# Two-operand marks and means, scatter semaphores by parity, and two result buffers in a sorted-token block

**Trace summary.** One profiled execution on the slowest core, in us unless ns is written; L12 is line 12 of the kernel. 1 busy time (PEld: TensorE's weight loads), 2 busy tenths in 40 slices (PEclk: granted clock), 3 DMA queues, 4 the chain that ended last, 5 costly groups with the idle time before them and its releaser, 6 DMA issues.

```text
span 650.3 us, 11314 instructions
## 1 busy us (share of the span) xinstructions
PE 531.1 (82%) x2948; PEld 392.9 (60%) x2948; DVE 442.9 (68%) x1043; ACT 374.4 (58%) x898; POOL 292.4 (45%) x332
## 2 busy tenths in 40 slices
PE   6989999987398786777877782099999999999970
PEld 4545445455277665656666562078888888888850
DVE  3878888411458887888889876057777777777751
ACT  6567877731345445443455432078788787887850
POOL 7444564410024777775766766202234234234242
PEclk9999999999669999999999986589999999999995
DMA  7678687449633555567545452435455455465330
GB/s 200 191 244 264 215 250 229 146 151 300 234 125 89 161 148 150 153 175 197 153 140 166 128 133 86 133 108 181 160 172 197 149 184 190 143 198 190 119 115 24
DMA packets 92032, 108.80 MB, mean 167 GB/s; under 512 B 6256, under 2 KB 75264, under 8 KB 91872
## 3 DMA queue, kind: packets, MB, share of 16 engines
q1 hardware_dynamic: 81056, 84.52, 43.9%
q0 software_dynamic: 6272, 17.08, 7.1%
q10 hardware_dynamic: 4672, 6.82, 3.0%
HBM read 64.74 MB, written 25.76 MB: 139 GB/s over the span
## 4 chain that ended last, share of the span: by engine, by line
PE 51%; DVE 13%; POOL 11%; issue 10%; DMA 8%; ACT 5%; SPq 1%; POOLq 0%; DVEq 0%; ACTq 0%
PE bank L1200 15%; PE bank L1300 14%; PE bank L1133 10%; POOL roots L1062 5%; PE bank L1123 5%; DMA sorted_rows<-rows,pos 3%; DMA convolved<-stage 3%; ACT cent L623 2%; DVE marks L889 2%; PE bank L1158 2%; PE bank L1115 1%; POOL roots L1055 1%; POOL l3g L1080 1%; DVE zT_lo L841 1%; DVE stats L858 1%
## 5 line engine op out<-in xcount | busy, mean ns | idle before, releaser
L1091 POOL DMA_INDIRECT out<-o_rows,dst x68 | 71.7, 1054 | 158.4 <-DVE dst L971 142.2
L947 DVE TENSOR_TENSOR hid_lo<-hid,hid_hi 128x512 fp32r<-128x512 f32 x136 | 94.0, 691 | 56.7 <-ACT hid_hi L657 29.4
L1133 PE MATMUL bank<-hT,win_taps 128*128 128x512 f32 (+2 forms) x192 | 87.3, 591 | 0.0
L1073 POOL DMA_INDIRECT sorted_rows<-rows,pos x64 | 66.9, 1046 | 30.9 <-issue 26.4
L612 ACT ACTIVATE mlp<-bank 112x512 f32<-112x512 f32 x48 | 28.8, 599 | 85.1 <-PE bank L1200 85.1
L1133 PEld LDWEIGHTS bank<-hT,win_taps 128*128 128x128 f32 x192 | 35.2, 190 | 38.2 <-issue 35.3
L1200 PE MATMUL bank<-h2T_hi,pick_up 128*128 128x512 f32 x136 | 56.1, 413 | 0.0
L1200 PE MATMUL bank<-zT_hi,w_hi 128*112 128x512 f32 x96 | 41.1, 428 | 17.1 <-issue 13.9
L1300 PE MATMUL bank<-hid_hi,pick_down 128*128 128x512 f32 x136 | 53.6, 397 | 0.2 <-DVE hid_lo L947 0.2
L1217 PE MATMUL bank<-l3g,mlp 112*128 112x128 f32 x384 | 50.6, 283 | 0.6 <-DVE mlp L848 0.6
L1217 PEld LDWEIGHTS bank<-l3g,mlp 112*128 112x128 f32 x384 | 46.5, 196 | 3.2 <-DVE mlp L848 1.4
(11 more groups left out here) (169 smaller groups left out, 1343.3 us busy)
## 6 DMA issues: line engine op xcount, KB each, us to landing
pick_up<-w_both SPq DMA_DIRECT2D x17, 514.0 KB
rows<-sorted_rows SPq DMA_DIRECT2D x17, 514.0 KB
pick_down<-w_both SPq DMA_DIRECT2D x17, 514.0 KB, 3.0
toep_middle<-filter SPq DMA_DIRECT2D x8, 1024.0 KB, 7.7
toep_front<-filter SPq DMA_DIRECT2D x6, 1024.0 KB, 6.9
rows<-sorted_rows SPq DMA_DIRECT2D x17, 256.0 KB, 3.4
gate_rows<-stage ACTq DMA_DIRECT2D x16, 256.0 KB, 4.2
convolved<-stage SPq DMA_DIRECT2D x16, 256.0 KB, 5.0
```

The lines of the kernel that those rows point to most:

```text
L947: dve.tensor_tensor(ring(hid_lo, k), ring(hid, k), ring(hid_hi, k).bitcast(F32), ALU.subtract).then_inc(S["hid_lo_s"], 1)
L1073: pool.indirect_dma_start(sorted_dram.ap(), bass.IndirectOffsetOnAxis(ap=pos[q % 2][:, j:j + 1], axis=0), rows[q][:, j * ROW:(j + 1) * ROW ...
L1091: pool.indirect_dma_start(out, bass.IndirectOffsetOnAxis(ap=dst[:, j:j + 1], axis=0), o_rows[:, j * P:(j + 1) * P], None).then_inc(stored[ ...
L1133: i = pe.matmul(by_sequence(dst[:, :])[:, :, lag:], win_taps[:, at:at + P], by_sequence(h[:, :])[:, :, 0:length - lag], start=lag == 0, st ...
```

**Old kernel.**

| what | before |
|---|---|
| median of 3 runs | 652.28 us |
| profiled execution: time, span | 652.11 us, 650.3 us |
| PE busy | 531.1 us (82%) |
| DVE busy | 442.9 us (68%) |
| ACT busy | 374.4 us (58%) |
| POOL busy | 292.4 us (45%) |
| PE busy, 300 to 350 us | 37.20 us of 50 |
| PE busy, 500 to 560 us | 60.00 us of 60 |

**Task.**

```python
h = _layernorm(x) * (1 + ca) + sa
x = x + ga * _L0_attn_ref(h, ...)        # convolution mixer, then gated MLP
h = _layernorm(x) * (1 + cb) + sb
x = x + gb * _L0_ffn_ref(h, ...)
# _L0_ffn_ref:
top1 = argmax(softmax(xf @ gate_w.T))    # one of two experts for each token
routing = expert[top1](xf)               # relu(xf @ w1 + b1) @ w2 + b2
shared = relu(xf @ sw1 + sb1) @ sw2 + sb2
return routing + shared
```

**Modification.** Marks and negated means, each a `tensor_scalar` before, are written with a second tensor operand of ones or minus ones. The four scatters of a group count on one semaphore for each parity of the group, and GpSimd no longer waits, ahead of its scatters, for those of the group before. In the expert part `o_rows` and `dst` are doubled; gain and result of the tile before come one chunk sooner; `place` is unrolled by parity.

```diff
+        dst = [sb(f"dst{i}", [P, TILES], U32) for i in range(2)]
+        minus = sb("minus", [P, TILES])
+        o_rows = [sb(f"o_rows{i}", [P, GT]) for i in range(2)]
-        sorted_out, stored = ([sem(f"{n}{j}") for j in range(TILES)] for n in ("sorted_out", "stored"))
+        sorted_out, stored = ([sem(f"{n}{i}") for i in range(2)] for n in ("sorted_out", "stored"))
+        ALL = 16 * TILES
...
+        def loaded_all(g, parity):
+            return g * (ALL // 2) + (ALL // 2 if parity else ALL)
...
-                    dve.tensor_scalar(e, score[:, :], 0.0, None, ALU.is_gt).then_inc(S["marks_s"], 1)
+                    dve.scalar_tensor_tensor(e, score[:, :], 0.0, ones[:, 0:TILES], ALU.is_gt, ALU.mult).then_inc(S["marks_s"], 1)
...
-                    dve.tensor_scalar(negm[:, :], mv[:, :].rearrange("p (j k) -> p j k", k=2)[:, :, 0], -1.0, None, ALU.mult).then_inc(S["mvar2"], 1)
+                    dve.tensor_tensor(negm[:, :], mv[:, :].rearrange("p (j k) -> p j k", k=2)[:, :, 0], minus[:, :], ALU.mult).then_inc(S["mvar2"], 1)
...
-                        for j in range(TILES):
-                            dve.wait_ge(sorted_out[j], 16 * (s - 5))
+                        dve.wait_ge(sorted_out[q % 2], loaded_all(s - 6, q % 2))
...
             def gain(t, parity):
                 dve.wait_ge(S["trO"], t + 1)
                 dve.wait_ge(rest_sem[parity], loaded(t, parity, 16))
-                if not (isinstance(t, int) and t == 0):
-                    for j in range(TILES):
-                        dve.wait_ge(stored[j], 16 * t)
+                if not (isinstance(t, int) and t < 2):
+                    dve.wait_ge(stored[parity], loaded_all(t - 2, parity))
...
+            GAIN_AT = 5
...
-                    if prev and k == 6:
+                    if prev and k == GAIN_AT:
                         gain(t - 1, 1 - parity)
-                if prev:
-                    result(t - 1, 1 - parity)
+                    if prev and k == GAIN_AT + 1:
+                        result(t - 1, 1 - parity)
...
                 if has(s, 4, loop):
-                    if has(s, 5, loop):
-                        for j in range(TILES):
-                            hold(pool, sorted_out[j], 16 * (s - 4))
                     pool.wait_ge(gb_in[q], s * 8 - 8 * q)
                     hold(pool, "pos_s", s - 3)
                     for j in range(TILES):
...
-            def place(t):
-                pool.wait_ge(S["dst_s"], t + 1)
-                hold(pool, "out_s", t + 1)
+            def place(t, parity):
+                pool.wait_ge(S["out_s"], t + 1)
+                hold(pool, "dst_s", t + 1)
```

More of the change, by code:

```diff
@@ L126, in adaln_block @@
         flags, far = (sb(n, [P, STEPS]) for n in ("flags", "far"))
-        dst = sb("dst", [P, TILES], U32)
+        dst = [sb(f"dst{i}", [P, TILES], U32) for i in range(2)]
+        minus = sb("minus", [P, TILES])
         other, tile_at = (sb(n, [1, STEPS], I32) for n in ("other", "tile_at"))
@@ L181, in adaln_block @@
         pick = [sb(f"pick_{n}", [P, EXPERT], F32R) for n in ("up", "down")]
-        ffoT, o_rows = (sb(n, [P, GT]) for n in ("ffoT", "o_rows"))
+        ffoT = sb("ffoT", [P, GT])
+        o_rows = [sb(f"o_rows{i}", [P, GT]) for i in range(2)]
         rest_in = [rows[i][:, 0:TILES * (ROW - P)] for i in range(2)]
@@ L330, in experts @@
         def experts(engine, step):
-            step(0, 0, False, True)
-            step(1, 1, True, True)
-            with engine.Fori(1, STEPS // 2) as h:
+            for t in range(4):
+                step(t, t % 2, t > 0, True)
+            with engine.Fori(2, STEPS // 2) as h:
                 step(h * 2, 0, True, True)
@@ L469, in step @@
                     if s >= 2 + ROW_SETS:
-                        for j in range(TILES):
-                            sp.wait_ge(sorted_out[j], 16 * (s - 1 - ROW_SETS))
+                        sp.wait_ge(sorted_out[s % 2], ALL * ((s - 2 - ROW_SETS) // 2 + 1))
                     load_gb(s - 2, (s - 2) % ROW_SETS)
@@ L478, in _ @@
                 step(s)
-            for j in range(TILES):
-                sp.wait_ge(sorted_out[j], 16 * NG)
+            for i in range(2):
+                sp.wait_ge(sorted_out[i], ALL * NG // 2)
             sp.wait_ge(S["table_s"], 2)
@@ L531, in _ @@
             part(STEPS - 1, 0, False, True)
-            for j in range(TILES):
-                sp.wait_ge(stored[j], 16 * STEPS)
+            for i in range(2):
+                sp.wait_ge(stored[i], ALL * ((STEPS + 1 - i) // 2))
         @block.scalar
@@ L760, in sorting_constants @@
                 dve.memset(ones[:, :], 1.0)
+                dve.memset(minus[:, :], -1.0)
                 dve.memset(marks[:, :], 0.0)
@@ L878, in step @@
                     if has(s, 7, loop):
-                        for j in range(TILES):
-                            dve.wait_ge(sorted_out[j], 16 * (s - 6))
+                        dve.wait_ge(sorted_out[1 - q % 2], loaded_all(s - 7, 1 - q % 2))
                     dve.wait_ge(S["gay_s"], s - 2)
@@ L951, in low_of_input @@
                 low_part(h2T[parity], bank[1], "h2T_lo")
-            o3 = o_rows[:, :].rearrange("p (j c) -> p j c", c=P)
+            o3 = [t[:, :].rearrange("p (j c) -> p j c", c=P) for t in o_rows]
             def gain(t, parity):
@@ L957, in gain @@
                 dve.wait_ge(rest_sem[parity], loaded(t, parity, 16))
-                if not (isinstance(t, int) and t == 0):
-                    for j in range(TILES):
-                        dve.wait_ge(stored[j], 16 * t)
-                dve.tensor_tensor(o3, bank[0][:, :].rearrange("p (j c) -> p j c", c=P), row_part(rest_in[parity], ROW - P, GB - P, GB), ALU.mult).then_inc(S["gain_s"], 1)
+                if not (isinstance(t, int) and t < 2):
+                    dve.wait_ge(stored[parity], loaded_all(t - 2, parity))
+                dve.tensor_tensor(o3[parity], bank[0][:, :].rearrange("p (j c) -> p j c", c=P), row_part(rest_in[parity], ROW - P, GB - P, GB), ALU.mult).then_inc(S["gain_s"], 1)
             def result(t, parity):
@@ L966, in result @@
                 dve.tensor_scalar(away[:, :], token, far[:, ds(t, 1)], None, ALU.subtract).then_inc(S["away_s"], 1)
-                dve.tensor_tensor(o3, o3, row_part(rest_in[parity], ROW - P, 0, P), ALU.add).then_inc(S["out_s"], 1)
+                dve.tensor_tensor(o3[parity], o3[parity], row_part(rest_in[parity], ROW - P, 0, P), ALU.add).then_inc(S["out_s"], 1)
                 dve.wait_ge(S["away_s"], t + 1)
@@ L970, in result @@
                 dve.wait_ge(S["far_s"], t + 1)
-                dve.tensor_tensor(dst[:, :], away[:, :], spare[:, :], ALU.min).then_inc(S["dst_s"], 1)
+                dve.tensor_tensor(dst[parity][:, :], away[:, :], spare[:, :], ALU.min).then_inc(S["dst_s"], 1)
+            GAIN_AT = 5
             def part(t, parity, prev, more):
@@ L1073, in step @@
                         pool.indirect_dma_start(sorted_dram.ap(), bass.IndirectOffsetOnAxis(ap=pos[q % 2][:, j:j + 1], axis=0),
-                                                rows[q][:, j * ROW:(j + 1) * ROW], None).then_inc(sorted_out[j], 16)
+                                                rows[q][:, j * ROW:(j + 1) * ROW], None).then_inc(sorted_out[q % 2], 16)
                 if has(s, 1, loop):
@@ L1085, in _ @@
             mixer(pool, step, 8)
-            def place(t):
-                pool.wait_ge(S["dst_s"], t + 1)
-                hold(pool, "out_s", t + 1)
+            def place(t, parity):
+                pool.wait_ge(S["out_s"], t + 1)
+                hold(pool, "dst_s", t + 1)
                 for j in range(TILES):
[L1091 to L1096, removed]
+                    pool.indirect_dma_start(out, bass.IndirectOffsetOnAxis(ap=dst[parity][:, j:j + 1], axis=0),
+                                            o_rows[parity][:, j * P:(j + 1) * P], None).then_inc(stored[parity], 16)
+            place(0, 0)
+            with pool.Fori(0, STEPS // 2) as h:
+                place(h * 2 + 1, 1)
+                place(h * 2 + 2, 0)
         @block.tensor
```

**Forecast.** The prediction saw no engine full in the mixer steps, bound by a loop through marks, GpSimd's roots and ScalarE's centring, and TensorE always busy in the expert part. Gains 21 + 3 + 5 = 29 us gave 623 us, range 612 to 637.

**After the run.** Run time went down by 1.2%.

The changed kernel takes 645.15 us (median of 4 runs, 643.35 to 645.17), the kernel before 652.34 us in 4 runs: ratio 0.9882, 95% interval 0.9853 to 0.991. That is 7 us faster where 29 were forecast. The profiled execution has a span of 643.3 us (before 650.3).

What follows compares the result with a forecast made beforehand.

Steps and rivals of the forecast that it cites:

- the largest term of the forecast: Mixer steps: two-operand marks take about 0.16 us, gaining 1.5 us in each of 14 steps, 21 us in all.
- a wait of the one-operand form for GpSimd: Mixer steps: marks' 2046 ns median, ending with GpSimd's l3g, read as a wait that the two-operand form would avoid.
- The comparison of medians: Mixer steps: one-operand marks have a median of 2046 ns, the two-operand form beside them, of the same size, 163 ns.
- the last gain no longer waiting for stores: End of the expert part: with a second buffer the last gain needs only the last transposes; 5 us gained.
- the earlier gain cost nothing there: Expert part: the earlier place of gain and result stays hidden behind TensorE, which is busy all the time.
- the scatters no longer waiting for those of the group before: End of the mixer steps: GpSimd's wait held the last scatter up for 3.01 us; 3 us gained.
- The strongest way to the other side: Two-operand marks wait just the same, and earlier gain delays hid_lo 0.6 us in each of 16 tiles: 654 us.

**Why the prediction was wrong.**

**The main cause.** The marks were rewritten to stop waiting for GpSimd, and they wait as before: the one-operand form had a median of 2046 ns, the two-operand form has 2047 ns. With the two-operand forms put alone into the kernel before, the time was 653.28 us against 651.82 us (ratio 1.001, 0.9991 to 1.003). So the largest term of the forecast, 21 us in the mixer steps, was worth nothing. All that the change gained, 7 us, comes from the end of the mixer steps and the end of the expert part (8.2 us in the trace, of which 1.2 are lost elsewhere).

**The step that failed.** The forecast read "a wait of the one-operand form for GpSimd" and took it that a two-operand form runs in 0.16 us beside GpSimd. It is not enough to change the form: in these runs an instruction of VectorE with two inputs in SBUF waits while GpSimd multiplies out l3g (its product of the MLP's last weights and the gains), and so does the one-operand form of marks on SBUF; one that takes its input, or one of its two, from PSUM doesn't. One step of the changed kernel shows an instruction of two inputs with one in PSUM and one with both in SBUF (timeline; the l3g row stands for two instructions of about 1 us each):

```profile
209.97 1.98 POOL L1083 TENSOR_TENSOR l3g<-l_sb,ga_rows 112x384 f32<-112x384 f32 x2 [5.05 <-PE bank L1221]
210.27 0.67 DVE L848 TENSOR_TENSOR zT_lo<-bank,zT_hi 128x512 fp32r<-128x512 f32 x1
210.86 0.15 DVE L895 SCALAR_TENSOR_TENSOR marks<-score,ones 128x4 bf16<-128x4 f32 x1
211.17 0.80 DVE L897 SCALAR_TENSOR_TENSOR back<-marks,from_end 128x4 f32<-128x4 bf16 x1 [0.16 <-DVE marks L895]
211.89 0.15 DVE L898 SCALAR_TENSOR_TENSOR rows<-marks,cst 128x4 f32<-128x4 bf16 x1
```

zT_lo (the low part of the transposed input of the MLP), with one input in PSUM, takes its usual 0.67 us inside l3g. Marks get in here close to where one l3g ends and the next begins (about 210.96); in most steps they don't, and the traces don't tell why. Back (the instruction behind marks), 128x4 elements with two inputs in SBUF, takes 0.80 us, until l3g ends at 211.95. The Trainium skill, page "SBUF — State Buffer", section "Who interferes with whom", states that VectorE's second SBUF input comes through a read interface shared with GpSimd, so that an instruction with two SBUF inputs contends with a GpSimd instruction that reads SBUF, and one with at most one SBUF input outside the two-port modes does not; the trace agrees (0.80 us for back beside l3g, 0.67 us for zT_lo in it).

**It could have been read.** The comparison of medians, 2046 ns for marks and 163 ns for back, compared two instructions in different places: back ran after marks, when l3g was over, and had nothing to wait for. Its maximum in the trace of the kernel before was already 760 ns, from the one step in which marks got through while l3g was running. A median says what an instruction costs where it stands, not what its form costs.

**The size was nearly right, for more than marks.** The forecast gave 1.5 us a step, 21 us in all, if marks were freed. With the score and the row's mark in PSUM, so that marks, back and the row's number each read at most one input in SBUF, a mixer step went from 13.51 to 12.12 us, 16.7 us over 12 steps, and the kernel took 626.46 us (ratio 0.9588). With marks alone reading PSUM, marks took 151 ns, back took over the wait with a median of 1323 ns, and the kernel took 638.97 us: to free one instruction of a row hands the wait to the next. With all three freed it moved once more, to the negated means, which in some steps took up to 0.63 us instead of 0.16. Why the one-operand marks waited on a single input in SBUF, while an instruction of statistics with a single input in SBUF took its usual 0.49 us beside l3g, no run here separates.

**The end of the expert part.** 5 us were forecast for the last gain no longer waiting for stores; with the result buffers alone the kernel took 647.77 us against 651.82 us, and in the trace of the changed kernel the stretch from the last up matmuls (the first of the expert part's two products) to the end fell by 4.83 us. In the middle TensorE stayed busy all the time (166.00 us of 166 from 440 us on), so the earlier gain cost nothing there, as forecast. In the last tile it did cost something: the time from the end of the last up matmul to the end of the last transposes was 5.18 us instead of 4.69, and TensorE stood idle 0.65 us instead of 0.20 before its last down matmuls, for a hid_lo that now comes behind the earlier result.

**The end of the mixer steps.** 3 us were forecast for the scatters no longer waiting for those of the group before; from GpSimd's last nmr (its small product before the centring) to the last landing the trace shows 3.38 us less, and what the changed kernel has over the one with the buffers alone is 3.1 us, an estimate, as the scatter waits were not changed alone. So far both terms stand. The strongest way to the other side had two halves, marks that wait just the same and an earlier gain that costs 0.6 us a tile. The first came true; the second didn't, and the kernel ended 7 us faster.

**What to carry to other kernels.**

When a VectorE instruction of a few elements takes microseconds and ends with a GpSimd instruction, ask where its inputs lie before you change its form: here it waited 2.05 us with one operand in SBUF and with two, and with its input in PSUM it took 0.15 us. Look at the whole row of instructions that falls beside the GpSimd instruction, since the wait moves to the first that is left with it. And compare forms only where they stand in the same place: the maximum of a short instruction tells more of what can hold it up than its median.

**What the runs showed beside this.**

The wait seems to go the other way too. GpSimd's power for the roots takes 1.67 us in some steps and 2.35 us in others, and the difference is as long as one VectorE instruction, xg (0.68 us), with two inputs in SBUF. Two steps of the kernel before, GpSimd's rows and VectorE's, from their timelines:

```profile
254.84 1.67 POOL L1062 TENSOR_TENSOR roots<-roots,half 128x8 f32<-128x8 f32 x1 [0.15 <-POOL roots L1055]
...
308.91 2.35 POOL L1062 TENSOR_TENSOR roots<-roots,half 128x8 f32<-128x8 f32 x1 [0.15 <-POOL roots L1055]
```

```profile
253.95 0.68 DVE L905 TENSOR_TENSOR xg<-res,ga_rows 128x512 f32<-128x512 f32 x1
...
309.04 0.68 DVE L905 TENSOR_TENSOR xg<-res,ga_rows 128x512 f32<-128x512 f32 x1
```

Where xg was over before the power began (254.63 against 254.84) it took 1.67 us; where xg began 0.13 us into it, 2.35 us. One step doesn't fit: with marks, back and the row's number reading PSUM, xg once began 0.68 us into the power, and the power still took 1.67 us. The power lies on the chain of the mixer steps; whether its 0.68 us could be had back by moving xg was not tried.

One thing stays open: in a few steps marks already wait while the last scatter before l3g is being issued (2.58 us, from 357.93 in the kernel before), while in the last steps, where no l3g follows, marks run beside a scatter in 0.15 us. The traces don't tell whether the scatter or an early start of l3g holds them.
